# Edge counting on TensorE: tile numbers of four visits read by one register load, four visits per loop turn

**Profile.** How to read it: one execution, slowest core, us unless ns; L and a number is a source line. 1 busy time by engine, 2 the same in 40 slices (tenths; PEclk the granted TensorE clock), 3 DMA queues, 4 the chain that set the end, 5 groups by cost and what they waited for, 6 DMA issues and landing times. The chain is left out here.

```text
span 848.1 us, 14549 instructions
## 1 busy us (share of the span) xinstructions
PE 737.7 (87%) x4697; PEld 643.1 (76%) x4698; DVE 590.0 (70%) x1216; ACT 449.4 (53%) x712; POOL 169.8 (20%) x154
## 2 busy tenths in 40 slices
PE   5877799997899998579989878999999999999994
PEld 4555598987698987459869765789877889778883
DVE  6999788888288886748959873764457545585452
ACT  1566476775467674148758753345523454254521
POOL 8000177760278870300000000000000000000000
PEclk9999899998699999579999998899998999989995
DMA  7943146654146664240000002002130021101000
GB/s 123 221 147 130 37 101 147 144 143 116 31 97 146 146 145 122 61 177 1 2 1 1 2 0 87 14 3 98 51 100 0 23 76 49 49 0 49 0 0 15
DMA packets 70518, 60.56 MB, mean 71 GB/s; under 512 B 11152, under 2 KB 64771, under 8 KB 70097
## 3 DMA queue, kind: packets, MB, share of 16 engines
q1 hardware_dynamic: 60375, 41.82, 17.9%
q0 software_dynamic: 9472, 7.67, 4.4%
q10 hardware_dynamic: 628, 10.52, 4.1%
HBM read 37.70 MB, written 22.16 MB: 71 GB/s over the span
## 5 line engine op out<-in xcount | busy, mean ns | idle before, releaser
L857 PE MATMUL psum<-src_hot,parts 125*128 125x312 f32 (+1 forms) x920 | 147.9, 317 | 16.5 <-DVE running L1115 13.8
L857 PEld LDWEIGHTS psum<-src_hot,parts 125*128 125x128 f32 x920 | 137.3, 194 | 20.9 <-DVE running L1115 10.3
L1115 DVE TENSOR_TENSOR_SCAN running<-keep_all,running,psum 128x625 f32<-128x625 f32 (+1 forms) x64 | 96.8, 1513 | 26.8 <-PE psum L867 15.2
L1040 POOL DMA_INDIRECT res<-pooled_rows,src_index x50 | 66.9, 1338 | 113.2 <-issue 94.2
L2029 DVE TENSOR_TENSOR hidden_lo<-hidden_row,hidden_hi 128x640 fp32r<-128x640 f32 x48 | 39.7, 826 | 67.6 <-ACT hidden_row L1943 67.3
L1106 DVE TENSOR_SCALAR src_hot<-src_all,node_col 125x626 fp32r (+1 forms) x160 | 81.0, 566 | 7.9 <-PE psum L857 7.7
L1943 ACT ACTIVATE hidden_hi<-psum,b_strong 128x640 fp32r<-128x640 f32 x48 | 38.1, 795 | 85.8 <-PE psum L1745 85.8
L961 ACT COPY rows<-psum 125x640 f32<-125x640 f32 x66 | 44.9, 680 | 62.1 <-PE psum L867 58.2
L1745 PE MATMUL psum<-w_hi,hidden_hi 128*128 128x256 f32 x240 | 70.7, 294 | 7.7 <-DVE hidden_lo L2029 7.7
L495 PE MATMUL psum<-onehot,dst_hot 125*125 125x500 bf16 x185 | 57.6, 397 | 16.9 <-DVE onehot L577 16.9
L1040 POOL DMA_INDIRECT got<-pooled_rows,src_index x50 | 66.9, 1337 | 18.9 <-issue 13.1
(11 more groups left out here) (293 smaller groups left out, 1619.6 us busy)
## 6 DMA issues: line engine op xcount, KB each, us to landing
max_rows<-rows SPq DMA_DIRECT2D x66, 280.0 KB
w_raw<-in_L_gnn_strong_W SPq DMA_DIRECT2D x24, 512.0 KB, 4.4
keep_all<-keep_row ACTq DMA_DIRECT2D x1, 5156.2 KB
src_all<-src_row ACTq DMA_DIRECT2D x1, 5035.4 KB
w_raw<-in_L_gnn_weak_W SPq DMA_DIRECT2D x6, 512.0 KB, 4.3
max_rows<-rows SPq DMA_DIRECT2D x66, 32.5 KB
b_weak<-in_L_gnn_weak_b SPq DMA_DIRECT2D x1, 1500.0 KB
res<-pooled_rows,src_index POOLq DMA_INDIRECT x50
```

The lines of the kernel that those rows point to most:

```text
L857: last = nc.tensor.matmul(messages(n, hi)[:, lo:hi], parts[:, part, s, :], src_hot[:, h % 2, s, lo:hi], start=k == 0, stop=k == 2 * T - 1)
L1040: pool.indirect_dma_start(out=got[q % 2][:, j, :], out_offset=None, in_=g.pooled_rows[layer], in_offset=bass.IndirectOffsetOnAxis(ap=g.src ...
L1115: nc.vector.tensor_tensor_scan(running[:, n % 2, :], g.keep_all[:, ds(group * N, N)], taken(n), 0.0 if first else running[:, (n + 1) % 2, ...
```

**Starting point.**

| what | value |
|---|---|
| median of three runs | 850.41 us |
| profiled execution: its own time, its span | 849.99 us, 848.1 us |
| TensorE matmul busy over the span | 737.7 us (87%) |
| VectorE busy over the span | 590.0 us (70%) |
| source one-hots (L577, VectorE), 185 | 58.1 us, 382 ns each |
| matmuls of 500 columns (L495, TensorE), 185 | 57.6 us, 397 ns each |
| first and last start of L495 | 22.0 and 95.8 us |
| VectorE busy from 26 to 60 us | 32.30 of 34 us |
| TensorE matmul busy from 26 to 60 us | 27.36 of 34 us |
| granted TensorE clock from 26 to 95 us | 1.00 |

**Task.**

```python
edge_index = jnp.stack([src, dst])            # 20625 edges, ordered by dst
x = _layernorm(x + L0(x, src, dst, ...))      # two SAGE layers: segment_max of x[src] by dst
x = _layernorm(x + L1(x, edge_index))         # segment_sum of x[col] by row
x = _layernorm(x + L2(x, edge_index, ...))    # three attention layers over the edges
x = _layernorm(x + L3(x, edge_index, ...))    # three mixture-of-experts layers over segment sums
```

**Modification.** TensorE's loop made two visits per turn, and each visit loaded its own tile number. Now a turn makes four visits, and one load at its head fetches four tile numbers into four registers. The visit before the loop loads its own number as before. The loops of VectorE and ScalarE and all semaphores are as they were. TensorE's loop goes from 18 turns to 9.

```diff
+    LOADED = 4
...
+                def load_tiles(v, visits):
+
+                    _, tiles = nc.values_load_multi_w_load_instructions(tile_reg[0:1, ds(v, visits)], engines=(mybir.EngineType.PE,),
+                                                                        min_val=0, max_val=T - 1)
+                    return tiles
+
-                def count_visit(v, parity, pair):
+                def count_visit(v, tile, parity, pair):
 
                     pe.wait_ge(dst_hot_ready_s if parity else dst_hot_ready_v, pair + 1)
-                    tile = pe.value_load(tile_reg[0:1, ds(v, 1)], min_val=0, max_val=T - 1)
                     for k in range(RING):
                         pe.wait_ge(onehot_ready, v * RING + (k + 1))
...
                 with pe.If(by_runs != 0):
                     pe.wait_ge(tiles_ready, 1)
-                    count_visit(0, 0, 0)
-                    with pe.Fori(0, VISITS // 2) as i:
-                        count_visit(i * 2 + 1, 1, i)
-                        count_visit(i * 2 + 2, 0, i + 1)
+                    count_visit(0, load_tiles(0, 1)[0], 0, 0)
+                    with pe.Fori(0, VISITS // LOADED) as i:
+                        tiles = load_tiles(i * LOADED + 1, LOADED)
+                        for n in range(1, LOADED + 1):
+                            count_visit(i * LOADED + n, tiles[n - 1], n % 2, i * (LOADED // 2) + n // 2)
```

More of the change, by code:

```diff
@@ L248, in adjacency @@
     ODD_EACH = 3
+    LOADED = 4
     REST = 5 * 512
-    assert ROW_PARTS * ROWS_EACH == CHUNKS and GROUPS * RING == CHUNKS and VISITS % (2 * ODD_EACH) == 1
+    assert ROW_PARTS * ROWS_EACH == CHUNKS and GROUPS * RING == CHUNKS and VISITS % (2 * ODD_EACH) == 1 and VISITS % LOADED == 1
     with ExitStack() as ctx:
```

**Effect.** New time over old: 1.0256, so slower.

The changed kernel takes 871.88 us (867.63 to 872.59, five runs) against 850.87 us before (846.22 to 853.19, five runs): a ratio of 1.0256, 95% interval 1.0221 to 1.029. It is 21.0 us slower.

What follows compares the result with a forecast made beforehand. TensorE barely sets the counting stage's pace, with VectorE right behind; 850.4 - 3.6 (VectorE's idle time) - 0.6 (closer end) = 846.2 us. Set a little higher for a possible remaining wait: 846.6 us, range 843.5 to 850.5 us.

Steps and rivals of the forecast that it cites:

- one gap of 0.5 us or somewhat more: Counting stage, TensorE: four visits need 6.24 us plus this single remaining gap, near 7 us against 7.84 us.
- TensorE to end closer behind the last one-hot: End of TensorE's work: 1.10 us behind the last one-hot before, estimated half of that after, saving another 0.6 us.
- The way to the other side that was named: Counting loop: longer body stalls 1.4 us per head, four visits take 8.51 us, kernel near 856.4 us; slower by over 0.5%: 0.06.
- The wait of 1.4 us: Longest wait in the counting stage before, seen once; taken as the stall at each head of a longer loop body.
- TensorE's gaps are its own register loads: Counting stage: TensorE's idle 0.29 us inside the turn and 0.51 us at its head are register load, plus branch at the head.
- VectorE could turn in 7.48 us for four visits: Counting stage: two VectorE turns cost 7.48 us whatever TensorE does, which limits the gain.
- the 3.6 us of VectorE's waiting: Counting stage: VectorE's idle time over the stage, 3.6 us, claimed as what can be won.

**Why the prediction was wrong.**

- **The main cause.** The change gathers what TensorE's sequencer does for four visits, the load of four tile numbers and four range checks, at the head of each turn, where no matmul is queued to run meanwhile, since the turn's last visit waits for VectorE's one-hots. The gap there went from 0.51 to 2.6 us, and behind it TensorE's clock falls to its lower level, so that matmuls of 500 columns take 0.62 instead of 0.38 us. Four visits take 10.39 instead of 7.87 us. Nine such turns make 9 x 2.52 = 22.7 us more; the kernel went from 850.87 to 871.88 us. With the same four loads in the same loop of four visits, the kernel took 846.13 us when each visit had its own load and 881.3 us when all four stood at the head.

- **How it splits.** In two turns before, the gaps are 2 x (0.29 + 0.51) = 1.60 us for four visits; after, in one turn, 2.57 and 0.34 us. That is 1.3 us more. The other 1.2 us are the slow clock: TensorE's matmuls are busy for 7.47 us a turn instead of 6.23 us. With the range checks left out, one turn in which the clock fell took 9.26 us and one in which it stayed 7.99 us, a difference of 1.27 us; and with the four loads at the head, matmuls that only kept TensorE at work brought the kernel from 881.3 to 867.49 us, 1.5 us a turn.

- **The step that failed.** The prediction took three loads of four out of the turn and kept "one gap of 0.5 us or somewhat more", as if a load of four cost about what a load of one costs. That gap measured 2.6 us. The load costs 1.01 against 0.30 us, and the range checks, about 0.28 us for each number, are not shared at all. The sequencer's work for four visits goes from 4 x 0.6 = 2.4 us (load and check of one number, from 48.1 to 48.7 us in one visit) to 2.1 us, so the change saves it hardly 0.3 us, while it loses what each load had hidden behind the last queued matmuls, 0.36 us at the head of a turn and some 0.6 us inside it (46.0 to 46.6 us in one visit), where the gap was only 0.29 us. The prediction itself expected TensorE to end closer behind the last one-hot, by half of 1.10 us, and that came true, with 0.54 us at a turn's end; it did not see that a load behind the turn's last matmuls then has almost nothing to hide behind. The Trainium skill, in "Runtime: NRT & Kernel Launch", section "Instruction fetch mechanics", puts a register load at about 200 ns per register even in bulk, there for registers read from HBM. The trace comes near that, here with the numbers in SBUF: (1.01 - 0.30) / 3 = 0.24 us for each further number.

- **What was not seen at all.** That the clock would answer to the gap. Before, with gaps of 0.29 and 0.51 us and a single one of 1.38 us, the granted clock was 1.00 from 26 to 95 us, and the prediction had no term for it. The Trainium skill, in "TensorE: Matmul & The Clock Gate", section "What's actually happening", says that the lower clock is the default and that activity lifts it. The trace agrees: with the head's pause filled by other matmuls the clock stayed at 1.00 from 46.9 to 57.3 us, and without them it was 0.67 over the same stretch.

- **The way to the other side that was named.** A longer loop body that stalls at each head by 1.4 us, with a time near 856.4 us. The side was right, the mechanism wrong, and the size less than a third of the loss. Four visits in a turn, each with its own load, ran in 846.13 us, so the longer body stalls nothing here. The wait of 1.4 us that it was taken from was a single slow register load, 1.17 us where 0.30 us is usual. The Trainium skill, in "Runtime: NRT & Kernel Launch", section "Instruction fetch mechanics", warns of a stall where a taken branch leaves the part of the program that is held; the branch of this loop shows none, with its body doubled: the gap at the head was 0.54 us.

- **What was right.** TensorE's gaps are its own register loads, though the waits blame VectorE: the load of before starts at 48.1 us and the visit follows at 48.97 us, when the first one-hot had been there for 1 us.

- **What stays unshown.** That VectorE could turn in 7.48 us for four visits if TensorE let it. With four visits in a turn and a load in each, VectorE still waited 2.8 us for TensorE (3.6 us before) and four visits took 7.84 us. The counting stage was about 0.9 us shorter there. The medians are 3.6 us apart, 846.13 and 849.76 us, but the interval of the ratio, 0.9939 to 0.9999, reaches almost to no gain, so it is not shown that the 3.6 us of VectorE's waiting can be won.

**What to carry to other kernels.**

Count what the sequencer does one after the other, not how many loads there are: a register load of n numbers with n range checks costs nearly as much as n loads, and it hides only behind matmuls that are already queued. So leave such loads spread out, one small one behind each stretch of queued work, rather than gather them at a loop's head; where a gathered load is wanted, the range checks are the first thing to take out if the values are bounded by construction. A gap on TensorE has to be priced twice, by its own length and, where it is as long as the 2.6 us here, by what the clock does after it.

**What was not expected of the hardware.**

- A register load on TensorE's sequencer takes 0.30 us for one number and 1.01 us for four; a range check takes 0.28 us for each.
- In the kernel before, the sequencer was only 0.36 us ahead of the matmuls, little more than one step of two matmuls (0.27 us), when it came to the load at a turn's head. The Trainium skill, in "TensorE: Matmul & The Clock Gate", section "Architectural detail: the array is 16× 32×32, not 1× 128×128", gives TensorE a queue of 64. No run here can fill it: each step waits for its one-hot, and with a ring of five buffers at most five steps, ten matmuls and their weight loads, can be queued.
- A gap of 2.6 us in each turn brought the clock down in every turn; a gap of 1.4 us, with the range checks left out, did so at one of eight heads, and the single one of 1.38 us in the kernel before did not; gaps of up to 0.8 us never did.
